# Layer 0's last sequence, item by item, between the items of layer 1

## The chip, the cores and the metric

The kernel runs on one core of a Trainium2 chip. The metric is device time in microseconds (us), as a median over runs. The engines named here are TensorE (PE, matmul; its weight load is PEld), VectorE (DVE), ScalarE (ACT), GpSimd (POOL) and the queue that issues transfers (SP). They run side by side and meet at semaphores.

## What is computed

A small audio tower over 4 sequences of 746 positions and 128 channels, in float32. With the parts that matter here:

```python
h = L0_tok(x)                                   # 5-frame window, ReLU, batch norm
h = h + L0_attn(layernorm(h))                   # layer 0: 8 heads, causal mask with every third key column off
h = h + L0_ffn(layernorm(h))                    # memory: per token 8 heads pick 8 rows each out of 16384 x 2 embeddings
h = h + L1_attn(layernorm(h))                   # layer 1: 8 heads, softmax over the 16 largest scores of 746
h = h + L1_ffn(layernorm(h))                    # 8 experts, 2 per token
```

`L0_ffn` fetches 64 rows of 1 KB for each token (a row of each table), takes the dot product with the down row, a gelu and a weight, and sums the up rows.

## The kernel before

Tokens stand in 24 tiles of 125, six to a sequence. An **item** is one head of one tile: 192 items in layer 0 and 192 in layer 1. A layer 0 item is a score matmul (L446) into bank 0 or 1 of PSUM, a masked minimum on VectorE (`mask_and_max`, L1143), an exponential on ScalarE (L822), transposes of the probabilities (L466), a copy (L854) and the matmuls with the values (L481). It works on 125 to 500 keys, 1 to 4 chunks of 125 by the tile's place in its sequence (1, 2, 3, 3, 4, 4). A layer 1 item works on all 746 keys: two score matmuls (L451 with 512 columns and L452 with 234) into two neighbouring banks, 0 and 1, one copy of both by ScalarE (`copy_scores`, L829), then `top16` on VectorE (max, replace, max, replace; from L1158 on) and an exponential (`exp_all`, L834). After eight items a tile is finished by turn, divide, back, out and add. The last 48 items of layer 1 (`alone`) use banks 0 and 1 and 6 and 7 by turns.

The memory (`L0_ffn`) runs beside both layers. GpSimd issues 64 gathers per tile (L1650), 1536 in all, in four groups of 16 into a ring of four parts in `arena`; before each group it waits for `ring_free` (L1647), which TensorE gives when it has summed that part (L598), 16 sums of a part at a time.

The order is written out by hand in **steps** k, from -10 to 200. A tile takes eight steps of the memory: `rank_step(k)` finds its rows, `mix_steps(k)` takes dots, scales (L940) and sums, the four sums of tile g in the steps 8g + 6, 8g + 7, 8g + 10 and 8g + 11. Beside these:

- In steps -10 to 54 the positions ("ticks") of layer 0's pipeline are dealt out by `ticks0(k)`. The steps -1 to 54 share what is left after tick 23 evenly.
- In steps 57 to 200 one item of layer 1 stands in each step; item n is in step 57 + n. In these steps layer 0 is done.
- After step 200 the last 48 items of layer 1 run alone, and then the experts.

```python
        ITEMS0 = TILES * B
        TICKS0 = ITEMS0 + EASY["rooted"]
            return range(TICKS_TILE1.stop + total * j // n, TICKS_TILE1.stop + total * (j + 1) // n) if j < n else range(0)
```

With 192 items the 56 steps hold 182 ticks, 3 or 4 each.

SP loads each tile's queries into one of three slots (`q_slot`) with eight transfers of 16 rows (L383), when VectorE has freed the slot, in one order for both layers.

## Time and profile before

| what | us |
|---|---|
| median of 3 runs (2993.95 to 3003.12) | 2997.84 |
| the profiled execution, its own time | 2991.97 |
| its span, first to last instruction | 2990.2 |
| first and last start of a gather | 129.9 and 2311.9 |
| first and last start of a layer 0 mask (L1143) | 65.9 and 856.4 |
| first and last start of `top16` (L1158) | 917.5 and 2383.3 |
| start of the last 48 items of layer 1 (L1189) | 2393.2 |

The table is read along the steps: the layer 0 items lie before 857, and steps 57 to 200 begin at 917.5. Times in the rows below are us from the start of the span, unless marked ns. The busy shares of a page are averages over stages with different limits, so the rows are taken by stretch.

### The profile page before, as it was taken

To read this page: it belongs to the slowest core of one execution; us is meant where nothing else is said; L and a number is where in the kernel's file an instruction comes from. 1 tells how busy PE (TensorE), PEld (TensorE's weight loads), DVE (VectorE), ACT (ScalarE), POOL (GpSimd) and SP (SyncE) were. 2 spreads that over 40 slices of the span, in tenths; PEclk is the share of its full clock that TensorE was granted. 3 is DMA by queue.
4 is the path that set the end of the run, shared out by engine and by line. 5 is a ranking of instruction groups with operands and counts; after the bars stand their busy time and mean duration, and the time that the engine had idled before them with its cause. 6 is when DMAs were issued, how large, how long until landed. Compare 5 with 4: busy or idle time off the path is not lost. (4 is left out here: it accounts for less than half of the span.)

```text
span 2990.2 us, 45320 instructions
## 1 busy us (share of the span) xinstructions
PE 2261.9 (76%) x11680; PEld 1578.8 (53%) x11680; DVE 2115.4 (71%) x8366; ACT 1533.7 (51%) x3268; POOL 1825.6 (61%) x1780
## 2 busy tenths in 40 slices
PE   4677787788867767766776676767766788889998
PEld 3445555555545556554555455555555566544444
DVE  3344545435567888887989888798886788866776
ACT  2333544445544545554555445555444466666665
POOL 0263555447667777777777777777777023346776
PEclk7788888788987888877888888888888899999999
DMA  3131222223333333333333333333333010000000
GB/s 67 28 89 50 78 78 78 68 62 99 93 92 95 105 103 104 103 101 102 104 102 103 102 103 102 104 102 104 104 101 101 3 59 3 1 1 4 7 4 7
DMA packets 91892, 217.84 MB, mean 73 GB/s; under 512 B 37664, under 2 KB 40891, under 8 KB 91397
## 3 DMA queue, kind: packets, MB, share of 16 engines
q0 software_dynamic: 73728, 201.42, 23.5%
q1 hardware_dynamic: 17503, 13.49, 1.9%
q8 instruction: 99, 1.62, 0.2%
q14 instruction: 140, 1.15, 0.1%
q10 hardware_dynamic: 422, 0.16, 0.0%
HBM read 210.35 MB, written 1.53 MB: 71 GB/s over the span
## 5 line engine op out<-in xcount | busy, mean ns | idle before, releaser
L1650 POOL DMA_INDIRECT arena<-in_tables,idx x1536 | 1508.6, 982 | 803.8 <-issue 453.9
L481 PE MATMUL psum<-att,v_b 125*17 125x125 f32 x3392 | 469.5, 287 | 64.5 <-PEq L477 64.5
L451 PE MATMUL psum<-QK,q_slot 128*125 128x512 f32 x384 | 265.2, 779 | 280.4 <-PEq L449 280.3
L940 ACT ACTIVATE arena<-arena,vals 125x128 f32<-125x128 f32 x1536 | 465.7, 391 | 10.8 <-ACTq L936 6.5
L1372 DVE CUSTOM_DVE_ANT_0 arena<-arena,xn 125x128 f32<-125x128 f32 x1536 | 340.8, 288 | 85.0 <-DMA arena<-in_tables,idx 81.6
L481 PEld LDWEIGHTS psum<-att,v_b 125*17 125x17 f32 x3392 | 316.3, 102 | 160.1 <-issue 88.0
L598 PE MATMUL psum<-arena,ident 125*125 125x128 f32 (+1 forms) x2624 | 375.9, 302 | 6.0 <-PEq L595 5.8
L834 ACT ACTIVATE att<-att,negmax 125x746 f32<-125x746 f32 x144 | 131.7, 915 | 462.6 <-ACTq L833 462.3
L598 PEld LDWEIGHTS psum<-arena,ident 125*125 125x125 f32 x2624 | 339.0, 193 | 43.8 <-issue 26.5
L1143 DVE CUSTOM_DVE_ANT_0 att<-psum,stage 125x375 f32<-125x375 f32 (+3 forms) x192 | 100.8, 526 | 349.1 <-DVEq L1140 343.6
L466 PE MATMUL psum<-ident,att 125*125 125x125 f32 x1696 | 300.0, 311 | 57.1 <-PEq L460 56.1
L466 PEld LDWEIGHTS psum<-ident,att 125*125 125x125 f32 x1696 | 280.9, 223 | 111.8 <-issue 93.0
L1666 POOL TENSOR_TENSOR att<-att 128x500 f32<-128x500 f32 x192 | 238.2, 1244 | 108.0 <-POOLq L1665 107.5
L1625 DVE TENSOR_TENSOR att<-psum,arena 128x1000 f32<-128x1000 f32 x192 | 229.0, 1198 | 98.4 <-DVEq L1624 97.5
L1095 ACT ACTIVATE att<-att,cols 128x1000 f32<-128x1000 f32 x192 | 215.8, 1128 | 113.5 <-ACTq L1094 113.3
L822 ACT ACTIVATE att<-att,negmax 125x375 f32<-125x375 f32 (+3 forms) x192 | 113.0, 589 | 267.0 <-ACTq L821 266.4
L451 PEld LDWEIGHTS psum<-QK,q_slot 128*125 128x125 f32 x384 | 69.4, 226 | 302.2 <-issue 298.4
L1660 POOL TENSOR_TENSOR att<-att,stage 125x746 f32<-125x746 f32 x48 | 78.6, 1638 | 244.4 <-POOLq L1658 244.4
L776 PE MATMUL psum<-att,arena 128*128 128x500 f32 x384 | 193.2, 585 | 11.5 <-PEq L775 11.4
L829 ACT COPY att<-psum 125x746 f32<-125x746 f32 x192 | 149.3, 778 | 90.7 <-ACTq L827 90.5
L761 PE MATMUL psum<-xT,arena 128*128 128x500 f32 x384 | 191.9, 582 | 0.0
L446 PE MATMUL psum<-QK,q_slot 128*125 128x375 f32 (+3 forms) x384 | 185.1, 569 | 0.0
(170 smaller groups left out, 3392.1 us busy)
## 6 DMA issues: line engine op xcount, KB each, us to landing
arena<-in_tables,idx POOLq DMA_INDIRECT x1536
q_slot<-QK SPq DMA_DIRECT2D x384, 7.8 KB
arena<-in_W SPq DMA_DIRECT2D x2, 2048.0 KB, 10.3
arena<-in_x SPq DMA_DIRECT2D x5, 186.5 KB
stage<-in_mask SPq DMA_DIRECT2D x1, 793.5 KB
pkwq<-in_pkwq SPq DMA_DIRECT2D x1, 512.0 KB, 13.6
pkkeys<-in_pkkeys SPq DMA_DIRECT2D x1, 512.0 KB, 14.0
out<-h_tok SPq DMA_DIRECT2D x2, 250.0 KB
```

Of the source, the lines that this page charges most:

```text
L451: pe.matmul(bank[at_bank][0:ROWS, :], lhsT, KT[:, 0:512], start=True, stop=True)
L466: ins = pe.transpose(dst, pr[n % 3][:, ROWS * c:ROWS * (c + 1)], ident[0:ROWS, 0:ROWS])
L481: ins = pe.matmul(bank[BANK_O][row:row + VW, column:column + ROWS], v_b[:, par, h, c, :], pt[n % 2][:, ROWS * c:ROWS * (c + 1)], start=(c ...
L598: ins = pe.matmul(sum_bank[:, 0:C * w], ident[0:ROWS, 0:ROWS], G[0:ROWS, c, r:r + w, C:2 * C] if w > 1 else G[0:ROWS, c, r, C:2 * C], star ...
L761: pe.matmul(bank[m % FF_RING][:, 0:GROUP], w1[:, m, :], xT[:, g * GROUP:(g + 1) * GROUP], start=True, stop=True).then_inc(z_ready, 1)
L776: pe.matmul(y_bank[g % 2][:, 0:GROUP], w2[:, m, :], g_sum[m % FF_RING], start=(m == 0), stop=(m == FCH - 1)).then_inc(chunk_done, 1)
L940: ins = act.activation(up, up, ACT.Copy, scale=vals[:, k:k + 1])
L1095: act.activation(zg[m % FF_RING], zg[m % FF_RING], ACT.Gelu, bias=col("b1", m)).then_inc(g_ready, 1)
L1372: ins = dve.tensor_tensor_reduce(down, down, xn2[:, g % 3, :], 1.0, 0.0, ALU.mult, ALU.add, xdot[:, k:k + 1])
L1625: dve.tensor_tensor(zg[m % FF_RING], bank[m % FF_RING][:, 0:GROUP].unsqueeze(1).to_broadcast([C, 2, GROUP]), gate[:, :, g * GROUP:(g + 1) ...
L1650: pool.indirect_dma_start(out=G[:, c, r, :], out_offset=None, in_=t["tables"], in_offset=bass.IndirectOffsetOnAxis(ap=idx[p][:, k:k + 1], ...
L1666: pool.tensor_tensor(g_sum[m % FF_RING], zg[m % FF_RING][:, 0, :], zg[m % FF_RING][:, 1, :], ALU.add).then_inc(gs_ready, 1)
```

## The change

Of layer 0 only the 144 items of the first three sequences stay in the ticks (`ITEMS0 = TILES * (B - 1)`); the steps -1 to 54 now share 134 ticks, 2 or 3 each. The 48 items of the last sequence go one by one into the steps from 59 on, one new item every second step, the last at step 153 (`late_item`), and each of their six tiles is finished over the next five steps (`late_tile`, in bank 5), with a square root of its own for each tile's norm.

A late item has bank 1 (`LATE`) for its scores, its transposes and its values one after another. That bank is got free thus: the layer 1 scores of an item are written in two parts, both into bank 0, and ScalarE copies the first (512 columns) before TensorE writes the second (234 columns, `s_half`); the copy of 746 columns in one is gone in steps 56 to 199. The last sequence gets its own queries and keys, values and output (`qk_late`, `v_late`, `o_late`; three more memsets at the start), layer 1 keeps two of the three query slots and the late items have the third. `W1` and `W2` are loaded one tile earlier in SP's order.

```diff
-        ITEMS0 = TILES * B
+        ITEMS0 = TILES * (B - 1)
...
+        LATE_AT = 59
+        LATE_ITEM = dict(scores=0, mask=1, exp=1, turn=1, move=2, values=2, copy=2)
+        LATE_TILE = dict(turn=0, divide=1, back=1, move=2, out=2, add=3, root=4, rooted=5)
+
+        def late_item(k, stage):
+            i, odd = divmod(k - LATE_ITEM[stage] - LATE_AT, 2)
+            return [i] if not odd and 0 <= i < TILES else []
+
+        def late_tile(k, stage):
+            i, rest = divmod(k - LATE_TILE[stage] - LATE_AT - 2 * H, 2 * H)
+            return [NT - TPB + i] if rest == 0 and 0 <= i < TPB else []
...
         @block.sync
+            for n in range(NT - TPB):
+                load_queries(n % Q_SLOTS, queries0(n // TPB), n % TPB)
+            load_queries(2, queries0(B - 1), 0)
+            for n in range(NT):
+                if n % 2 == 0 and 1 <= n // 2 - 1 < TPB:
+                    load_queries(2, queries0(B - 1), n // 2 - 1)
+                if n == NT - TPB + 2:
+                    sp.wait_ge(memory_done, 1)
+                    sp.sem_inc(memory_done, -1)
+                    sp.dma_start(w1, t["W1"]).then_inc(loaded_ffn, 16)
+                    sp.dma_start(w2, t["W2"]).then_inc(loaded_ffn, 16)
+                load_queries(n % 2, QK[:, n // TPB % 2, 0, :], n % TPB)
...
         @block.tensor
+            def scores1_part(n, part):
+
+                tile = n // H
+                KT = QK[:, tile // TPB % 2, 1, :]
+                if part == 0:
+                    lhsT = query(tile % 2, n % H)
                     pe.wait_ge(s_free, 1)
                     pe.sem_inc(s_free, -1)
-                    at_bank = s1_banks(n)
-                    pe.matmul(bank[at_bank][0:ROWS, :], lhsT, KT[:, 0:512], start=True, stop=True)
-                    pe.matmul(bank[at_bank + 1][0:ROWS, 0:T_REAL - 512], lhsT, KT[:, 512:T_REAL],
-                              start=True, stop=True).then_inc(s_ready, 1)
+                    pe.matmul(bank[s1_banks(n)][0:ROWS, :], lhsT, KT[:, 0:512], start=True, stop=True).then_inc(s_ready, 1)
+                    return
+                lhsT = q_slot[tile % 2][:, ROWS * (n % H):ROWS * (n % H + 1)]
+                if not alone(n):
+                    pe.wait_ge(s_half, 1)
+                    pe.sem_inc(s_half, -1)
+                pe.matmul(bank[s1_banks(n) + alone(n)][0:ROWS, 0:T_REAL - 512], lhsT, KT[:, 512:T_REAL],
+                          start=True, stop=True).then_inc(s_ready, 1)
+
+            def scores1(n):
+                scores1_part(n, 0)
+                scores1_part(n, 1)
...
+            def late_scores(k):
+                for n in late_item(k, "scores"):
+                    w = ROWS * chunks0[n // H]
+                    lhsT = query(2, n % H)
+                    pe.wait_ge(late_free, 1)
+                    pe.sem_inc(late_free, -1)
+                    pe.matmul(bank[LATE][0:ROWS, 0:w], lhsT, keys0(B - 1)[:, 0:w], start=True, stop=True).then_inc(late_s, 1)
+
+            def late_turn(k):
+                for n in late_item(k, "turn"):
+                    pe.wait_ge(late_p_ready, 1)
+                    pe.sem_inc(late_p_ready, -1)
+                    for c in range(chunks0[n // H]):
+                        ins = pe.transpose(bank[LATE][0:ROWS, ROWS * c:ROWS * (c + 1)],
+                                           late_p[:, ROWS * c:ROWS * (c + 1)], ident[0:ROWS, 0:ROWS])
+                    ins.then_inc(late_t, 1)
+
+            def late_values(k):
+                for n in late_item(k, "values"):
+                    h, last = n % H, chunks0[n // H] - 1
+                    row = QUAD * (h % 4)
+                    pe.wait_ge(late_pt_ready, 1)
+                    pe.sem_inc(late_pt_ready, -1)
+                    for c in range(last + 1):
+                        ins = pe.matmul(bank[LATE][row:row + VW, 0:ROWS], v_late[:, h, c, :],
+                                        late_pt[:, ROWS * c:ROWS * (c + 1)], start=(c == 0), stop=(c == last))
+                    ins.then_inc(late_o, 1)
+
+            def late_finish(k):
+                for _ in late_tile(k, "turn"):
+                    finish_turn(BANK_X, 1)
+                for _ in late_tile(k, "back"):
+                    finish_back(BANK_X, 1)
+                for _ in late_tile(k, "out"):
+                    finish_out(0, BANK_X, 1)
...
+            def tick1(n, k):
+                split = n + 1 < D_ITEMS
+                if split:
+                    scores1_part(n + 1, 0)
+                elif n + 1 == D_ITEMS:
+                    scores1(n + 1)
                 elif n == D_ITEMS:
                     pe.wait_ge(usum_free, 1)
                     take(BANK_Y)
-                    scores(1, slot1(n + 1), n + 1)
+                    scores1(n + 1)
                 if D_ITEMS <= n and n + 2 < ITEMS1:
-                    scores(1, slot1(n + 2), n + 2)
+                    scores1(n + 2)
                 if 1 <= n <= ITEMS1:
                     transposes(1, n - 1, n == 1)
+                late_values(k)
+                if split:
+                    scores1_part(n + 1, 1)
                 if 2 <= n <= ITEMS1 + 1:
-                    values(1, slot1(n - 2), n - 2, n - 2 == ITEMS1 - 1)
+                    values(1, n - 2, n - 2 == ITEMS1 - 1)
...
+                        tick1(n, k)
                 if not early:
                     sums_piece(k)
                 project_piece(k)
                 if n >= 0:
+                    late_turn(k)
+                    late_finish(k)
                     tick1_end(n, BANK_Y)
                     prepare(n, BANK_Y)
                 rank_piece(k)
+                late_scores(k)
...
         @block.scalar
+            def copy_part_scores(n, part):
+                begin, end = ((0, 512), (512, T_REAL))[part]
                 act.wait_ge(s_ready, 1)
                 act.sem_inc(s_ready, -1)
-                at_s = 512 * s1_banks(n)
-                act.copy(s1[n % 2][:, 0:T_REAL], psum[0:ROWS, at_s:at_s + T_REAL]).then_inc(s_here, 1)
+                act.copy(s1[n % 2][:, begin:end], bank[0][0:ROWS, 0:end - begin]).then_inc((s_half, s_here)[part], 1)
...
+            def late_move(k):
+                for n in late_item(k, "move"):
+                    w = ROWS * chunks0[n // H]
+                    act.wait_ge(late_t, 1)
+                    act.sem_inc(late_t, -1)
+                    act.copy(late_pt[:, 0:w], bank[LATE][0:ROWS, 0:w]).then_inc(late_pt_ready, 1)
+
+            def late_rest(k):
+                for n in late_item(k, "exp"):
+                    w = ROWS * chunks0[n // H]
+                    act.wait_ge(late_masked, 1)
+                    act.sem_inc(late_masked, -1)
+                    act.activation(late_p[:, 0:w], late_p[:, 0:w], ACT.Exp,
+                                   bias=negmax[:, 3:4], scale=-1.0).then_inc(late_p_ready, 1)
+                for n in late_item(k, "copy"):
+                    h = n % H
+                    row = QUAD * (h % 4)
+                    act.wait_ge(late_o, 1)
+                    act.sem_inc(late_o, -1)
+                    ins = act.copy(o_late[row:row + VW, h // 4, :], bank[LATE][row:row + VW, 0:ROWS])
+                    if h == H - 1:
+                        both(ins, late_free, osb_ready[LATE])
+                    else:
+                        ins.then_inc(late_free, 1)
...
+                    for _ in late_tile(k, "move"):
+                        finish_back(BANK_X, 1)
+                    for tile in late_tile(k, "root"):
+                        root(tile, tile + 1)
+                    late_move(k)
+                if n + 1 == D_ITEMS:
                     copy_scores(n + 1)
+                elif n >= -1:
+                    copy_part_scores(n + 1, 0)
                 if n >= 1:
                     move(1, n - 1)
+                if -1 <= n < D_ITEMS - 1:
+                    copy_part_scores(n + 1, 1)
+                late_rest(k)
...
         @block.vector
+            def late_mask(k):
+                for n in late_item(k, "mask"):
+                    i = n // H
+                    w = ROWS * chunks0[i]
+                    dve.wait_ge(late_s, 1)
+                    dve.sem_inc(late_s, -1)
+                    if n % H == H - 1:
+                        dve.sem_inc(slot_free[2], 1)
+                    dve.tensor_tensor_reduce(late_p[:, 0:w], bank[LATE][0:ROWS, 0:w],
+                                             mask0[:, MASK0_AT[i]:MASK0_AT[i] + w],
+                                             -SCALE0, -NEG, ALU.add, ALU.min, negmax[:, 3:4]).then_inc(late_masked, 1)
+
+            def late_finish(k):
+                for _ in late_tile(k, "divide"):
+                    finish_divide(BANK_X, 1)
+                for tile in late_tile(k, "add"):
+                    finish_add(tile, BANK_X, 1)
+                    norm_stats(tile, tile + 1)
+                for tile in late_tile(k, "rooted"):
+                    norm_root(tile, tile + 1)
...
-                    for _ in top16(n):
+                    for j, _ in enumerate(top16(n)):
+                        if j == 2:
+                            late_mask(k)
...
                     item_end(n, BANK_Y)
+                    late_finish(k)
```

Not shown: the semaphores of the turn, divide, back and out steps are doubled (`_a`, `_b`); `finish_turn`, `finish_back`, `finish_out`, `finish_divide` and `finish_add` take an argument `late` that picks them; `copy_scores` waits for two matmuls' semaphores; the score functions are renamed.

How the rows move on TensorE, first in the early steps. Before, from the turn of tile 3's normalised tokens (L557, step 14) to its first query matmuls (L565, step 15):

```order
L557 MATMUL psum<-ident,xn 128x125
L466 MATMUL psum<-ident,att 125x125 x3
L481 MATMUL psum<-att,v_b 17x125 x3
L446 MATMUL psum<-QK,q_slot 125x375
L514 MATMUL psum<-xT,a0w 128x373
L598 MATMUL psum<-arena,ident 125x256 x8
L466 MATMUL psum<-ident,att 125x125 x3
L481 MATMUL psum<-att,v_b 17x125 x3
L446 MATMUL psum<-QK,q_slot 125x375
L498 MATMUL psum<-ident,o_tok 128x125
L466 MATMUL psum<-ident,att 125x125 x3
L481 MATMUL psum<-att,v_b 17x125 x3
```

The same place after the change (L649 is the turn, L690 the sum, L519, L535 and L484 are an item's transposes, values and scores, L657 the query matmuls):

```order
L649 MATMUL psum<-ident,xn 128x125
L519 MATMUL psum<-ident,att 125x125 x2
L535 MATMUL psum<-att,v_b 17x125 x2
L484 MATMUL psum<-QK,q_slot 125x250
L690 MATMUL psum<-arena,ident 125x256 x8
L519 MATMUL psum<-ident,att 125x125 x2
L535 MATMUL psum<-att,v_b 17x125 x2
L484 MATMUL psum<-QK,q_slot 125x375
L561 MATMUL psum<-a0w,oT 125x128
L562 MATMUL psum<-rows,ones_row 125x128
L657 MATMUL psum<-x2T,pkwq 128x125 x4
```

Two ticks stand in this step where three stood, and the layer 0 items of the same step are earlier ones.

TensorE from step 74 into step 75, before (L598 are the memory's sums, L577 its ranking scores):

```order
L451 MATMUL psum<-QK,q_slot 125x512
L452 MATMUL psum<-QK,q_slot 125x234
L466 MATMUL psum<-ident,att 125x125 x6
L481 MATMUL psum<-att,v_b 17x125 x6
L598 MATMUL psum<-arena,ident 125x128 x16
L577 MATMUL psum<-pkkeys,qhT 125x128 x8
L451 MATMUL psum<-QK,q_slot 125x512
L452 MATMUL psum<-QK,q_slot 125x234
```

And after, the same steps (L495 and L501 are the two parts of the scores; L578, L589 and L571 the transposes, values and scores of late items):

```order
L495 MATMUL psum<-QK,q_slot 125x512
L519 MATMUL psum<-ident,att 125x125 x6
L501 MATMUL psum<-QK,q_slot 125x234
L535 MATMUL psum<-att,v_b 17x125 x6
L690 MATMUL psum<-arena,ident 125x128 x16
L578 MATMUL psum<-ident,stage 125x125
L669 MATMUL psum<-pkkeys,qhT 125x128 x8
L495 MATMUL psum<-QK,q_slot 125x512
L519 MATMUL psum<-ident,att 125x125 x6
L589 MATMUL psum<-stage,v_late 17x125
L501 MATMUL psum<-QK,q_slot 125x234
L535 MATMUL psum<-att,v_b 17x125 x6
```

The second score matmul now stands behind six transposes and, in every second step, behind a late item's values.

ScalarE in step 74, before (L834 is `exp_all`, L829 the copy of the scores, L857 that of the transposes, L917 the ranking's queries, L940 the memory's scaling):

```order
L834 ACTIVATE att<-att,negmax 125x746
L829 COPY att<-psum 125x746
L857 COPY att<-psum 125x750
L917 ACTIVATE qhT<-psum,cols 128x125 x4
L940 ACTIVATE arena<-arena,vals 125x128 x16
```

And after, steps 74 and 75 (L938 is `exp_all`, L933 the two parts of the scores' copy, L961 the copy of the transposes, L988, L981 and L995 a late item's exponential and copies):

```order
L938 ACTIVATE att<-att,negmax 125x746
L933 COPY att<-psum 125x512
L961 COPY att<-psum 125x750
L933 COPY att<-psum 125x234
L988 ACTIVATE stage<-stage,negmax 125x125
L1047 ACTIVATE qhT<-psum,cols 128x125 x4
L1070 ACTIVATE arena<-arena,vals 125x128 x16
L938 ACTIVATE att<-att,negmax 125x746
L967 COPY o_sb<-psum 128x250
L981 COPY stage<-psum 125x125
L933 COPY att<-psum 125x512
L961 COPY att<-psum 125x750
```

The next item's last score columns are copied behind the transposes, and a late item's exponential stands ahead of the memory's scaling.

## Rows read from the trace of the kernel before

**Rows 1.** page, whole span, busy time of each engine.

```profile
span 2990.2 us, 45320 instructions
...
PE 2261.9 (76%) x11680; PEld 1578.8 (53%) x11680; DVE 2115.4 (71%) x8366; ACT 1533.7 (51%) x3268; POOL 1825.6 (61%) x1780
```

**Rows 2.** page, 40 slices of the span: GpSimd's busy tenths, bytes moved.

```profile
POOL 0263555447667777777777777777777023346776
...
GB/s 67 28 89 50 78 78 78 68 62 99 93 92 95 105 103 104 103 101 102 104 102 103 102 103 102 104 102 104 104 101 101 3 59 3 1 1 4 7 4 7
```

**Rows 3.** windows: length, busy of PE, PEld, DVE, ACT, POOL, clock, DMA share, GB/s.

```profile
148.00:917.00 769.00, 607.61 (x2917) 412.28 (x2915) 375.47 (x2156) 353.27 (x927) 428.55 (x446) 0.85 0.28 79
300.00:850.00 550.00, 448.64 (x2181) 304.94 (x2181) 267.44 (x1545) 264.76 (x707) 311.76 (x324) 0.87 0.28 80
917.00:2323.00 1406.00, 978.45 (x6107) 773.71 (x6108) 1190.95 (x5248) 714.37 (x1757) 1066.24 (x1077) 0.84 0.36 102
```

**Rows 4.** groups by line, GpSimd, 129 to 210, 300 to 850, 960 to 2312.

```profile
L1650 POOL DMA_INDIRECT arena<-in_tables,idx x64 | 60.8, 949 | 148.7 <-POOLq L1647 130.1 <-issue 18.6
...
L1650 POOL DMA_INDIRECT arena<-in_tables,idx x324 | 311.8, 962 | 234.4 <-POOLq L1647 135.4 <-issue 98.7 <-POOLq L1644 0.3
...
L1650 POOL DMA_INDIRECT arena<-in_tables,idx x1042 | 1033.8, 992 | 319.3 <-issue 306.5 <-POOLq L1647 10.7 <-POOLq L1644 2.1
```

**Rows 5.** GpSimd's waits, 266 to 960: total, times, longest.

```profile
POOL arena L1650 <- POOLq L1647: 206.7, 22, 55.2
```

**Rows 6.** windows, instructions of line 1143 alone, two neighbouring stretches.

```profile
688.00:740.00 52.00, 5.75 (x32) 0.80 0.34 94
612.00:688.00 76.00, 10.90 (x32) 0.91 0.24 70
```

**Rows 7.** groups by line, TensorE, 300 to 850.

```profile
L446 PE MATMUL psum<-QK,q_slot 128*125 128x375 f32 (+3 forms) x264 | 128.9, 574 | 0.0
L481 PE MATMUL psum<-att,v_b 125*17 125x125 f32 x768 | 116.8, 292 | 37.2 <-PEq L477 37.2
L466 PE MATMUL psum<-ident,att 125*125 125x125 f32 x384 | 74.7, 306 | 26.2 <-PEq L460 25.7
```

**Rows 8.** groups by line, VectorE, 300 to 850.

```profile
L1143 DVE CUSTOM_DVE_ANT_0 att<-psum,stage 125x375 f32<-125x375 f32 (+3 forms) x132 | 71.2, 540 | 228.8 <-DVEq L1140 223.6 <-issue 3.0 <-PE psum L446 1.9
L1143 DVE DVE_READ_ACCUMULATOR2_ANT negmax<- 125x1 f32 x132 | 10.9, 83 | 0.0
L1113 DVE BATCH_NORM_STATS2 stats<-h_tok 125x6 f32<-125x128 f32 x24 | 5.0, 278 | 0.5 <-DVEq L1105 0.5
L1201 DVE TENSOR_TENSOR o_tok<-psum,o_rec 125x128 f32<-125x128 f32 x17 | 5.0, 291 | 2.9 <-DVEq L1105 0.5
```

**Rows 9.** groups by line, VectorE, 960 to 2312.

```profile
L1372 DVE CUSTOM_DVE_ANT_0 arena<-arena,xn 125x128 f32<-125x128 f32 x1040 | 232.4, 288 | 71.8 <-DMA arena<-in_tables,idx 71.8
L1158 DVE MAX8 m<-att 125x8 f32<-125x746 f32 x132 | 123.4, 935 | 48.5 <-DVEq L1149 43.6 <-ACT att L829 4.1 <-DVEq L1105 0.5
```

**Rows 10.** groups by line, ScalarE, 960 to 2312.

```profile
L834 ACT ACTIVATE att<-att,negmax 125x746 f32<-125x746 f32 x131 | 119.8, 914 | 425.6 <-ACTq L833 425.2 <-issue 0.3
L829 ACT COPY att<-psum 125x746 f32<-125x746 f32 x131 | 101.5, 775 | 75.7 <-ACTq L827 75.5
L806 ACT ACT_TABLE_LOAD x4 | 5.1, 1283 | 16.8 <-ACTq L805 16.8
```

**Rows 11.** timeline around one short step: the copy, then its reader.

```profile
1218.53 0.78 ACT L829 COPY att<-psum 125x746 f32<-125x746 f32 x1 [0.56 <-ACTq L827]
...
1221.16 0.93 DVE L1158 MAX8 m<-att 125x8 f32<-125x746 f32 x1
```

**Rows 12.** groups by line, TensorE, 960 to 2312.

```profile
L451 PE MATMUL psum<-QK,q_slot 128*125 128x512 f32 x264 | 191.0, 813 | 256.7 <-PEq L449 256.7
L452 PE MATMUL psum<-QK,q_slot 128*125 128x234 f32 x264 | 95.6, 452 | 0.0
```

**Rows 13.** the loads of queries, 917 to 2300: shortest, median, longest ns.

```profile
L383 SPq DMA_DIRECT2D q_slot<-QK x124: 507/589/1612, 917.0 to 2149.8; - x124
```

168 lines of the change are left out of this document (90 added, 78 removed).

## The prediction

> **What bounds the kernel now.** I read the page from the top and then the trace by stretch. The shares of the whole span name no bound: TensorE 76%, VectorE 71%, GpSimd 61% [rows 1]. The slices show two stretches. GpSimd is busy for about 5 tenths up to slice 9 and for 7 from slice 10 to 30, with 100 GB/s and more [rows 2]. That is the change from the layer 0 items to the layer 1 items.
>
> In the later stretch GpSimd sets the time. From 960 to 2312 it issued 1042 gathers. Each took 992 ns, and of its idle time 306.5 us is issue between gathers and only 12.8 us is waiting for a semaphore [rows 4]. So a gather comes every (1033.8 + 319.3) / 1042 = 1.30 us, and the eight gathers of a step make 10.4 us. The window from 917 to 2323 [rows 3] holds the 136 steps from step 57 on, 10.3 us each. GpSimd there has no gap that a faster engine could close.
>
> In the early stretch it is the other way round. The window from 148 to 917 holds the 58 steps from step -1 to 56 in 769 us, 13.3 us each [rows 3]. Eight gathers of 962 ns with their issue (98.7 us for 324) need 8 x 1.27 = 10.1 us. The rest is waiting: 135.4 us for `ring_free` between 300 and 850 [rows 4], and 206.7 us from 266 to 960, of which the first, 55.2 us, ended at 265 and lies ahead of that stretch [rows 5]. So 151.5 us of GpSimd's time after 266 is waiting for TensorE's sums. TensorE is busy for 448.6 of 550 us there, VectorE for 267.4 and ScalarE for 264.8 [rows 3], and VectorE's largest wait, 223.6 us, is for TensorE's scores [rows 8]. That the layer 0 items set this pace, and not the memory's own work, is shown by two neighbouring stretches with 16 items each (32 instructions of line 1143, two for each item). Items of 1 and 2 chunks took 52 us, 3.25 each, and items of 4 chunks took 76 us, 4.75 each [rows 6]. That is 0.60 us per chunk, near the 0.195 + 0.304 us that a chunk costs TensorE in transposes and values (74.7 and 116.8 us over 384 chunks) [rows 7].
>
> **The change, part by part.**
>
> *Removed: 48 layer 0 items from the early steps*, so 134 ticks in 56 steps where there were 182: 2.39 per step in place of 3.25. An item's price comes from TensorE's rows over 132 items: scores 128.9, values 116.8, transposes 74.7, together 320.4 us or 2.43 each. The waits that belong to items, 37.2 before the values and 25.7 before the transposes, add 62.9 / 132 = 0.48 [rows 7]. That is 2.91 us. I leave out two terms of opposite sign and about 0.2 us each, the overlap of the groups and the matmuls at the end of a tile. 48 x 2.91 = 140 us. From below the price is 2.43 less 10% for overlap, 2.2 us or 105 us in all. From above it is the whole time per item, 550 / 132 = 4.17 us, which gives 200 us, but GpSimd's pace caps that: 151.5 us of waiting after 266, and ahead of it 8 steps with 0.86 tick less at 2.91 us, 20 us, together 172 us.
>
> *Light tiles.* Where the items have 1 or 2 chunks, the thinner steps would fall below GpSimd's 10.1 us. 16 such items fill 6.7 steps then, 67 us of gathers. On the engines they need their 52 us and the memory's own work of 1.8 more steps, at (4.17 - 2.91) x 3.25 = 4.1 us each, 59 us. So up to 8 us are not to be had at each of three such places. The ring lets the engines run ahead by about a step, which gives part of it back. I take 2 each, 6 us, out of 0 to 24.
>
> *Added: 48 late items in the steps 59 to 153.* VectorE gets a mask of 0.54 + 0.083 us for each [rows 8], 29.9 us, and at a tile's end seven short operations like the 0.28 and 0.29 us of L1113 and L1201, 6 x 7 x 0.29 = 12.2 us. That is 42 us. The cover is its waiting for gathers, 71.8 us in 132 steps [rows 9], so 52 us in 95 steps. About 10 us of it is left, and if the cover were gone every microsecond added would count. TensorE gets 2.43 us an item, 117 us. It is busy for 978 of 1406 us [rows 3] and waits 256.7 us for the scores' turn alone [rows 12]. ScalarE gets three operations, each shorter than 0.91 us (L834), at most 131 us, and it waits 425 us ahead of L834 [rows 10].
>
> *A fuller VectorE slows the gathers a little.* They take 949 ns alone, 962 with VectorE at 49% and 992 at 85% [rows 3, 4], so 83 ns for the whole of VectorE. 42 us more in some 985 is 4 points, 3.5 ns on 760 gathers, 3 us. With 1 us for the rest I book 4 us.
>
> *The split scores, in all 144 shared steps.* What is late is the last 234 columns. In place of a copy of 0.78 us [rows 10] ScalarE copies 512 columns (about 0.53 by columns), then the transposes (750 columns, like 0.78), then the rest (0.25, or 0.78 as the upper bound). So the scores are whole some 0.8 to 1.3 us later. Behind the new wait (`s_half`) on TensorE stand the values and the sums, and behind these GpSimd's ring. The cover is the time from the end of the copy to its reader. In a short step the copy ended at 1219.31 and VectorE began to read at 1221.16, 1.85 us later [rows 11]. I take nothing for it. With this cover gone the price is TensorE's second part, 2 x 0.45 us [rows 12], and a copy of up to 0.78 us, 1.7 us a step.
>
> *Square roots.* Six tiles take one each where one served the sequence. A root and the way back to the exponential are two table loads of 1283 ns [rows 10], so five more pairs are 12.8 us of ScalarE, which is busy for 51% of that stretch. I take nothing. The Trainium skill (ScalarE: Activation LUTs, What ACT_TABLE_LOAD costs) speaks against the change here: it puts a drain of about 1380 ns behind each load, some 2.66 us a switch, and by it the five pairs would be 27 us. On the path, the row's price would make the forecast 13 us longer and the page's 27 us.
>
> *Loads and the rest.* A late tile's queries are eight loads at 0.59 us [rows 13], 4.7 us of SP. They can start when the tile before has had its last mask, and they are wanted at the end of the next step, some 10 us on. Uncovered they would cost five times 4.7 us. Layer 1's two slots leave each load seven steps. The three new memsets lie before the first input is there. The tail after the last gather, from 2312 to the end, is not touched.
>
> **The sum.** 140 - 6 - 4 = 130 us off the profiled execution's own 2991.97 us gives 2862. The median shown is 5.9 us above that execution, and on its scale the forecast is 2868 us. I expect the early steps at about 11 us and the later ones at 10.4.
>
> **The rivals.**
>
> *GpSimd is the bound everywhere.* The items take more of the early idle time with them than I priced. 4.75 and 3.25 us an item speak for it, TensorE's 82% against it. The cap gives 172 - 4 = 168 us, 2830 us. 0.20.
>
> *The later steps pay.* VectorE has 10 us left in 95 steps. Late masks or the split scores add half a microsecond a step, 48 us, and the result is 2916 us. For it: VectorE at 85%. Against it: its waits are for gathers, and they are spread over the stretch. 0.17.
>
> *The split scores set the step (slower).* The round trip TensorE, ScalarE, TensorE, ScalarE stands ahead of `top16` and nothing covers it: 144 x 1.7 = 245 us, less 130, which is 3113 us. It decides from 130 / 144 = 0.90 us a step on. TensorE stays busy in several steps running, so the margin may be smaller in some. The margin of 1.85 us speaks against it. 0.06.
>
> *The change doesn't do what it says.* The early steps keep their length because the memory's own chain sets them, and 4 us are lost: 3002 us. The two stretches of 16 items speak against it [rows 6]. 0.05.
>
> **How the numbers follow.** The forecast has 0.52, with a range of its own from 2838 (item price 3.5 us) to 2895 (2.2 us and the light tiles in full). A measurement here can tell 0.3%, 9 us. Faster by more than that are the forecast and the first two rivals, 0.89; within it is the last, 0.05; slower is the third, 0.06. The range from 2826 to 2916 takes in both of the faster rivals.
>
> **What would show it.** In the profile after: step 57 begins near 790 (917.5 - 130). GpSimd's waits for `ring_free` fall from 206.7 to some 60 us, the first long one apart. Its gathers stay back to back from then to the last, which starts near 2182. VectorE's waiting for gathers falls from 71.8 to some 30 us. The distance from the last gather to the end stays at 678 us. The forecast is wrong if GpSimd waits for the ring in the later stretch, or if VectorE waits for the scores' copy (ahead of the max in `top16`) by more than the 44 us of now.

## The result, and the profile after

The changed kernel takes 2915.2 us (median of 4 runs, 2907.45 to 2933.85) beside 2998.27 us of the kernel before on the same chip: a ratio of 0.9732, 95% interval 0.9683 to 0.978. Measured again with more runs it was 2930.18 us (6 runs) beside 2992.7 (11 runs), 0.9786 [0.9763, 0.981]. By these two ratios the change makes the kernel 64 to 80 us faster, and the forecast was 130.

The page after, whole span (core 0): the head, and some of the slices that answer to [rows 1] and [rows 2].

```profile
span 2912.3 us, 45932 instructions
...
PE 2259.9 (78%) x11680; PEld 1537.7 (53%) x11680; DVE 2115.2 (73%) x8379; ACT 1580.4 (54%) x3469; POOL 1820.4 (63%) x1780
...
POOL 0164756664777777777777777777774023356776
```

The number of TensorE's instructions is the same and its busy time is too (2261.9 and 2259.9). The work has only moved. GpSimd's tenths in slices 4 to 8 went from 5, 5, 5, 4, 4 to 7, 5, 6, 6, 6. Its run of slices at 7 tenths ends with slice 29 now, where it ended with slice 30.

Two instructions mark the stretches: the first maximum of `top16` (line 1158 before, 1298 after), which starts for the first time in step 57, and the gathers. Of before and then of after: the count, shortest, median and longest duration in ns, then the first and last start.

```profile
L1158 DVE MAX8 m<-att x144: 924/937/940, 917.5 to 2383.3; 125x8 f32<-125x746 f32 x144
L1650 POOL DMA_INDIRECT arena<-in_tables,idx x1536: 940/946/2140, 129.9 to 2311.9; - x192
```

```profile
L1298 DVE MAX8 m<-att x144: 924/939/940, 816.1 to 2302.2; 125x8 f32<-125x746 f32 x144
L1820 POOL DMA_INDIRECT arena<-in_tables,idx x1536: 940/946/2139, 127.6 to 2226.9; - x192
```

Step 57 came 101.4 us earlier, where some 130 were forecast (790 us), and the last gather 85.0 us. From the start of step 57 to that of step 201 it took 1475.7 us before and 1495.7 after. From there to the end it was 597.0 and 600.5. The second profile of the changed kernel has 823.2, 1498.8 and 603.3. I use the means of all profiled kernels below that share the stretch: step 57 at 814.2 (eight kernels, 807.1 to 823.2), 1500.5 us to step 201 (eight, 1495.7 to 1505.9) and 602.3 us to the end. So the early steps gave 103 us, the later ones lost 25, and the rest lost 5: 73 us.

The windows after that answer to [rows 3], same columns.

```profile
148.00:816.00 668.00, 510.55 (x2368) 350.03 (x2367) 346.51 (x2028) 302.15 (x816) 423.94 (x443) 0.83 0.31 89
816.00:2237.00 1421.00, 1065.31 (x6652) 792.28 (x6652) 1217.64 (x5384) 810.35 (x2060) 1063.89 (x1078) 0.89 0.35 102
```

In the early stretch TensorE was busy for 607.6 us before and for 510.6 now. That is 97 us less for 48 items, 2.02 each, where I had priced 2.43. The rest of the stretch, what is not busy, is 161 and 157 us. The waits per item that I had priced at 0.48 us did shrink, but others took their place. TensorE's waits after, 148 to 816 (total, times, longest):

```profile
PE psum L606 <- PEq L458: 49.4, 18, 6.4
PE psum L535 <- PEq L531: 28.3, 14, 3.2
PE psum L519 <- PEq L513: 23.6, 14, 6.9
PE psum L627 <- PEq L458: 13.5, 1, 13.5
```

The values (L535) wait 28.3 us, and 44.7 before; the transposes (L519) 23.6, and 30.9 before; together 24 us less. The projections (L606) wait 49.4, and 41.9 before. The first layer 1 projection (L627) waits 13.5 for VectorE (`conv_ready`), where it waited 2.5 before. This is the change-over between the layers, and the kernel before stood there too, under other lines: 7.2 us before the turn (L428), 7.2 before a layer 0 output (L506) and these 2.5. GpSimd's waits for the ring, 266 to 860, which answer to [rows 5], its later gathers, 816 to 2230 [rows 4], and VectorE's later groups and two waits, 860 to 2230 [rows 9]:

```profile
POOL arena L1820 <- POOLq L1817: 88.2, 14, 18.0
```

```profile
L1820 POOL DMA_INDIRECT arena<-in_tables,idx x1078 | 1064.5, 987 | 348.3 <-issue 318.8 <-POOLq L1817 28.6 <-POOLq L1814 0.9
```

```profile
L1535 DVE CUSTOM_DVE_ANT_0 arena<-arena,xn 125x128 f32<-125x128 f32 x1042 | 232.7, 286 | 40.2 <-DMA arena<-in_tables,idx 40.2
L1298 DVE MAX8 m<-att 125x8 f32<-125x746 f32 x132 | 123.5, 936 | 43.2 <-DVEq L1289 38.6 <-ACT att L933 3.2 <-DVEq L1245 0.5
L1362 DVE CUSTOM_DVE_ANT_0 stage<-psum,stage 125x375 f32<-125x375 f32 (+3 forms) x47 | 24.1, 513 | 13.8 <-DVEq L1359 13.8
...
DVE h_tok L1567 <- DVEq L1564: 20.4, 14, 4.8
```

VectorE's wait for gathers fell from 71.8 to 40.2, near the 30 forecast, and its wait ahead of the first maximum fell from 43.6 to 38.6. That sum alone would say that the split scores' copy is never late; the kernels with the split alone, below, say otherwise. VectorE's wait for the memory's last sum (L1567) is 20.4 us, where it was 4.2. And GpSimd no longer stays back to back. From step 57 on it waits 18.7 us for the ring in pieces of 1.4 to 5.8 us, at 1303, 1389, 1475, 1812, 1853 and 1899; before, one piece of 0.9 us was the longest. (The 28.6 of the row above and the 10.7 of [rows 4] hold many short pieces too.) These are waits for TensorE's sums and not for indices: where such a wait stands ahead of a tile's first gather, early or late, the tile's indices (L1496) had been written 8 us or more before it ended. Four waits for a late mask (L1362), 13.8 us, stand in the same steps as a layer 1 projection.

### The profile page after: what moved, and what is told of

It is laid out like the page before. It is cut to its first block and busy times, and to the rows that moved or that the text cites. A ratio compares the mean times of both kernels' runs of the same rounds, so it can differ in the third digit from the quotient of the medians.

```text
span 2912.3 us, 45932 instructions
## 1 busy us (share of the span) xinstructions
PE 2259.9 (78%) x11680; PEld 1537.7 (53%) x11680; DVE 2115.2 (73%) x8379; ACT 1580.4 (54%) x3469; POOL 1820.4 (63%) x1780
## 5 line engine op out<-in xcount | busy, mean ns | idle before, releaser
L535 PE MATMUL psum<-att,v_b 125*17 125x125 f32 x3120 | 453.6, 298 | 34.1 <-PEq L531 34.1
L1070 ACT ACTIVATE arena<-arena,vals 125x128 f32<-125x128 f32 x1536 | 462.4, 389 | 15.6 <-ACTq L1066 10.7
L535 PEld LDWEIGHTS psum<-att,v_b 125*17 125x17 f32 x3120 | 302.9, 106 | 157.6 <-issue 96.2
L690 PE MATMUL psum<-arena,ident 125*125 125x128 f32 (+1 forms) x2624 | 371.3, 300 | 7.8 <-PEq L687 7.7
L690 PEld LDWEIGHTS psum<-arena,ident 125*125 125x125 f32 x2624 | 335.8, 192 | 44.9 <-issue 29.6
L519 PEld LDWEIGHTS psum<-ident,att 125*125 125x125 f32 x1560 | 250.0, 217 | 168.2 <-issue 160.5
L938 ACT ACTIVATE att<-att,negmax 125x746 f32<-125x746 f32 x144 | 131.7, 914 | 361.0 <-ACTq L937 354.4
L495 PE MATMUL psum<-QK,q_slot 128*125 128x512 f32 x384 | 240.4, 712 | 95.7 <-PEq L494 95.5
L1836 POOL TENSOR_TENSOR att<-att 128x500 f32<-128x500 f32 x192 | 238.3, 1245 | 109.6 <-POOLq L1835 108.7
L519 PE MATMUL psum<-ident,att 125*125 125x125 f32 x1560 | 267.2, 306 | 47.4 <-PEq L513 47.1
L1283 DVE CUSTOM_DVE_ANT_0 att<-psum,stage 125x375 f32<-125x375 f32 (+3 forms) x144 | 75.6, 526 | 268.4 <-DVEq L1280 267.8
L501 PE MATMUL psum<-QK,q_slot 128*125 128x234 f32 x384 | 135.1, 437 | 163.8 <-PEq L500 162.8
L920 ACT ACTIVATE att<-att,negmax 125x375 f32<-125x375 f32 (+3 forms) x144 | 84.6, 588 | 211.9 <-ACTq L919 211.7
L933 ACT COPY att<-psum 125x512 f32<-125x512 f32 (+1 forms) x288 | 134.9, 468 | 109.2 <-ACTq L932 106.7
L501 PEld LDWEIGHTS psum<-QK,q_slot 128*125 128x125 f32 x384 | 67.8, 209 | 219.9 <-issue 219.7
## 6 DMA issues: line engine op xcount, KB each, us to landing
pkkeys<-in_pkkeys SPq DMA_DIRECT2D x1, 512.0 KB, 13.9
```

What stands on the lines that cost most here:

```text
L495: pe.matmul(bank[s1_banks(n)][0:ROWS, :], lhsT, KT[:, 0:512], start=True, stop=True).then_inc(s_ready, 1)
L501: pe.matmul(bank[s1_banks(n) + alone(n)][0:ROWS, 0:T_REAL - 512], lhsT, KT[:, 512:T_REAL], start=True, stop=True).then_inc(s_ready, 1)
L519: ins = pe.transpose(dst, pr[n % 3][:, ROWS * c:ROWS * (c + 1)], ident[0:ROWS, 0:ROWS])
L535: ins = pe.matmul(bank[BANK_O][row:row + VW, column:column + ROWS], v_n[:, h, c, :], pt[n % 2][:, ROWS * c:ROWS * (c + 1)], start=(c == 0) ...
L690: ins = pe.matmul(sum_bank[:, 0:C * w], ident[0:ROWS, 0:ROWS], G[0:ROWS, c, r:r + w, C:2 * C] if w > 1 else G[0:ROWS, c, r, C:2 * C], star ...
L1070: ins = act.activation(up, up, ACT.Copy, scale=vals[:, k:k + 1])
```

## The experiments

Times are medians. "Step 57" is the first start of the first maximum in the kernel's profile, "57 to 201" as above. Each ratio is to the kernel before on the same chip. The last column sums GpSimd's single waits for the ring of 0.8 us and more, from 148 us on. Each step mark comes from one profiled execution.

| kernel | us | ratio, 95% interval | step 57 | 57 to 201 | ring waits before / after step 57 |
|---|---|---|---|---|---|
| before | 2998 | 1 | 917.5 | 1475.7 | 205.0 / 0.9 |
| changed | 2915.2 | 0.9732 [0.9683, 0.978] | 816.1 | 1495.7 | 109.6 / 18.7 |
| after_again | 2930.2 | 0.9786 [0.9763, 0.981] | 823.2 | 1498.8 | 112.2 / 23.5 |
| no_late_whole | 2896.7 | 0.9664 [0.9646, 0.9681] | 818.2 | 1476.8 | 112.4 / 0.9 |
| no_late_split | 2905.6 | 0.9702 [0.968, 0.9724] | 809.9 | 1482.1 | 103.5 / 6.5 |
| before_split | 3004.4 | 1.002 [1.0009, 1.0032] | 917.6 | 1482.6 | 204.8 / 5.7 |
| three_tiles_left | 2950.6 | 0.9855 [0.9834, 0.9876] | 866.5 | 1479.2 | 160.7 / 2.1 |
| nine_tiles_left | 2869.7 | 0.9585 [0.9564, 0.9606] | 783.7 | 1485.3 | 80.5 / 0 |
| after_scores_first | 2921.6 | 0.9746 [0.9726, 0.9765] | 814.8 | 1502.4 | 105.0 / 24.7 |
| after_add_later | 2922.2 | 0.977 [0.9748, 0.9792] | 810.6 | 1502.4 | 103.3 / 29.3 |
| after_mask_later | 2929.4 | 0.9792 [0.9768, 0.9817] | 812.2 | 1513.0 | 102.7 / 40.5 |
| after_roots | 2922.2 | 0.9753 [0.9734, 0.9773] | 813.4 | 1502.7 | 105.3 / 31.2 |
| after_gap | 2933.8 | 0.98 [0.9782, 0.9819] | 807.1 | 1513.2 | 99.0 / 40.8 |
| after_gap_roots | 2930.1 | 0.9782 [0.9761, 0.9804] | 815.9 | 1509.6 | 105.5 / 38.7 |
| after_extra_matmul | 2925.2 | 0.9779 [0.9763, 0.9796] | 817.2 | 1497.6 | 106.7 / 26.7 |
| after_three_extra | 2944.8 | 0.9841 [0.9824, 0.9859] | 842.6 | 1499.8 | 130.1 / 29.1 |
| after_light_values | 2911.3 | 0.9727 [0.9709, 0.9745] | 804.4 | 1502.5 | 98.1 / 27.0 |
| after_extra_max | 2961.0 | 0.9891 [0.9872, 0.991] | 865.8 | 1505.9 | 157.5 / 34.1 |
| after_max_behind | 2953.3 | 0.9863 [0.9831, 0.9896] | 843.1 | 1502.7 | 136.1 / 23.7 |
| after_extra_copy | 2938.1 | 0.9809 [0.9788, 0.983] | 825.5 | 1500.6 | 116.2 / 23.6 |

### The parts of the change alone

**no_late_whole** and **no_late_split.** The last sequence's layer 0 attention is left out, with whole and with split scores.

```
 def late_item(k, stage):
-    return [i] if not odd and 0 <= i < TILES else []
+    return []
 def tick1(n, k):
-    split = n + 1 < D_ITEMS
+    split = False                  # no_late_whole alone, with whole copies
```

> The changed kernel with the last sequence's layer 0 attention left out altogether (its 48 items, their tile ends, their square roots) and the layer 1 scores copied whole again, as before the change. The early steps are those of the changed kernel, the later ones those of the kernel before. My theory: the early gain is the 101 us that the changed kernel has at the first top16 (917.5 against 816.1), and the 22 us that it loses between there and the end come from the late work alone. Then step 57 begins at 816 and the span is 2990.2 - 101.4 = 2889 us. Rival: the later steps lose their time whatever stands in them (because the early stretch ended sooner or the order of loads changed), and the span stays near 2912 us.

> The same with the last sequence's layer 0 attention left out, but with the layer 1 scores in two parts as in the changed kernel. My theory: the split is hidden where GpSimd sets the pace, and shows only in the eight steps after the last gather, where nothing else bounds: 4 us, a span of 2893 us, and no waiting for ring_free after 900. Rival: the split is what makes the later steps longer; then the span is near 2910 us.

**before_split.** The kernel before, with the scores' second part behind the transposes, in the first part's bank.

```
-    pe.matmul(bank[at_bank + 1][0:ROWS, 0:T_REAL - 512], ...).then_inc(s_ready, 1)
...
     transposes(1, n - 1, n == 1)
+    if split:
+        scores1_rest(slot1(n + 1), n + 1)
```

> The kernel before with one edit: the layer 1 scores of the shared steps in two parts through one bank. Layer 0 and everything else stay. My theory: 4 us slower than before, 2994 us of span, all of it after the last gather. Rival, the one with the round trip on the path: 0.1 us or more a step, 15 us and more, with waiting ahead of the first max of top16 well over the 58 us of before.

The split costs 5.3 us from step 57 to 201 without late items and 6.9 us in the kernel before, and 0.2% of the whole in the second pair. In the first pair the medians are 8.9 us apart. So it is not nothing, and it is far from the 1.7 us a step of the slower rival. The cost is in the three projection blocks: the eight steps from 97, 145 and 193 on are each 3 to 6 us longer, and the other steps together give 4 to 8 us back. I had expected it behind the last gather alone. The copy is late there, as the slower rival said. VectorE's waits ahead of the first maximum, all 144 of them together, go from 58.3 us to 73.6 in the kernel before, and from 56.8 to 67.1 without late items. Of before_split:

```profile
  DVEq L1171: 73.6, 78
```

TensorE's groups of the split kernel, 960 to 2312, show the new cover being used: the first part now waits 157.1 us for its turn, where it waited 256.7 [rows 12].

```profile
L451 PE MATMUL psum<-QK,q_slot 128*125 128x512 f32 x263 | 182.0, 780 | 157.1 <-PEq L450 157.1
```

The late items cost the rest. From 1482.1 to the mean of 1500.5 it is 18 us for 48 items, and ring waits go from 6.5 to some 25 us. The early gain is the same with the late items (814.2) and without (818.2, 809.9).

**three_tiles_left** and **nine_tiles_left.** The split and the late items are out; 24 and 72 items leave the early steps where the change moves 48.

```
-ITEMS0 = TILES * (B - 1)
+ITEMS0 = TILES * (B - 1) + 3 * H      # nine_tiles_left: - 3 * H
```

> The kernel before with only the last three tiles of layer 0 (24 items, of 3 and 4 chunks) left out, the rest of the last sequence in the early steps; whole score copies. It asks how the early gain grows with the items. Linear theory: the price of an item is the same for the first and the last one taken away, 101 us / 48 = 2.1 us at the mean of 2.83 chunks and 0.5 us more for a chunk, so 2.5 us for these, 60 us, and step 57 begins at 857. Saturation theory: the first items are worth my 2.9 us (3.3 for these heavier ones) and GpSimd's pace cuts the rest, so 79 us, 838.

> Layer 0 attention of the last nine tiles left out (72 items) and with it the projection of the last sequence; whole score copies. 24 items (60 us) and one of three projections (about 31 us of TensorE's matmuls and waits) less than in no_late_whole, where step 57 began at 818. If nothing but the engines' work set the early pace it would begin at 727. If GpSimd's pace is the cap that I named, its waiting for the ring goes from 112 us to near the first wait of some 25 us, and step 57 begins near 735. If the memory's own chain of steps is the floor (the rival that would also explain the small gain), it begins above 780 and GpSimd still waits for 70 us and more.

The first 24 items (the tiles with the most chunks) gave 51.0 us, 2.1 each; the next 24, the light ones, 866.5 - 818.2 = 48.3 us, 2.0 each. By the ratios it is 43 and 57 us. The linear theory had 60 for the heavy ones, which would leave 41 for the light. So the price does not depend on the chunks as TensorE's rows would have it (transposes and values are more than half of them). A third group, with a projection that leaves too, gave only 34.5 us more, although GpSimd still waits 80.5 us there. That is what the expectation gave to its rival, a floor from the memory's own chain of steps (above 780, with 70 us of waits and more). So the price is no constant, and it falls long before GpSimd's cap. Which link of that chain sets the floor, no run shows.

### Attempts to win the later loss back

**after_scores_first**, **after_add_later**, **after_mask_later.** In projection steps the late scores go ahead of the projection; the value addition of the memory goes behind the first maximum; the late mask and exponential go later in the step.

```
 tick1(n, k)
+if projecting1(k):
+    late_scores(k)
...
-if u == MIX_LAST:
+if u == MIX_LAST and not late_add:
     pk_add(g)
...
-if j == 2:
+if j == 4:
     late_mask(k)
```

> The changed kernel with one edit: in the steps in which layer 1 projects a sequence (101 to 104 and 149 to 152) TensorE writes a late item's scores before the projection and the ranking and not behind them. VectorE waited 13.8 us for late scores at four places there. If TensorE's order in these steps is the cause of the later loss, most of these waits go and the last gather starts 8 to 12 us earlier, a span of 2900 to 2904 us. Rival: TensorE then waits for ScalarE's late copy and the time only moves; 2912 us.

> The changed kernel with one edit: in the later steps VectorE adds the memory's sum one piece later, behind the first max of top16 and not at the start of the step, where it waited for TensorE's last sum (27 us over the later steps, 10 before the change). If TensorE's lateness reaches VectorE there and so the ring, the later steps get 10 to 15 us shorter and the time about 2903 us. Rival: the late item's own work on VectorE is the cost, and nothing moves by more than 4 us.

> The changed kernel with one edit on three engines: a late item's mask stands behind the second replacement of top16, its exponential behind the memory's scaling and its transposes at the end of TensorE's step, so that each has more time for what it waits for. If late scores and a held up TensorE are what the late items cost beyond VectorE's work, the waiting of 14 us ahead of the masks goes and the time is 2900 to 2905 us. Rival: ScalarE and TensorE are then held up at the end of the step, and it is 2915 us or more.

None is faster than the changed kernel: the ratios lie between its two, 0.9732 and 0.9786, or are not told from the second. In the first the waits for a late mask are gone and the wait ahead of the first maximum is longer instead. The last takes longer in the later stretch, 1513.0 us from 57 to 201. A wait on VectorE that is moved away comes back at its neighbour.

**after_roots**, **after_gap**, **after_gap_roots.** Three groups of square roots instead of six; no late item in the projection block of step 145.

```
+ROOTS = {20: (18, 21), 22: (21, 23), 23: (23, 24)}
...
+GAPS = (999, 145)
...
+def late_step(i):
+    k = LATE_AT + 2 * i
+    k += 12 * (k >= GAPS[0])
+    return k + 12 * (k >= GAPS[1])
```

> The changed kernel with the square roots of the last sequence's six norm groups in layer 1's steps taken in three groups instead (tiles 18 to 20, 21 and 22, 23), the same work otherwise. A square root costs ScalarE a table load of 1.283 us ahead of it and another one ahead of the next exponential; the changed kernel's trace has 23 loads at the root's line and 10 at the layer-1 exponentials where the kernel before has 18 and 5. Theory of the forecast: the loads lie in ScalarE's idle time, and the time stays within 4 us of the changed kernel's 2915. Rival: each pair of loads delays the step it stands in by 2.6 us, so that three pairs fewer give back some 8 us, 2907, and the blocks of steps with a root get shorter by 2 to 3 us each.

> The changed kernel with the late items' schedule stopped for 12 steps at step 145, where the third sequence's layer-1 projection stands: the last items run in steps 157 to 165 instead of 145 to 153, and what follows them 12 steps later. Late items then meet only one projection block. Theory: a late item costs most where a projection is in the same steps (the waits for the late mask at steps 101 to 104 and 149 to 152, 2.2 and 4.9 us in the second block); the block of steps 145 to 152 falls from 97.7 to about 94 us, the ring waits of 1812, 1853 and 1899 (10.1 us) fall to some 5, and steps 57 to 201 take 1490 instead of 1495.7; the median comes to 2910. Rival: the late items cost the same wherever they stand, and it stays at 2915 within 3 us.

> Both of the last two edits: the late items held back for 12 steps at the projection of step 145, and three square root groups instead of six. It is the candidate for a kernel that beats the changed one. If both edits give what their theories say at best (5 and 8 us), 2902; if the loads are hidden and only the gap helps, 2910; if neither helps, 2915.

The six table loads less gave nothing (1502.7 us from 57 to 201, inside the spread of the unedited stretch), as forecast. The gap did what it was meant to in its own block: steps 145 to 160 took 173.2 us instead of 179.0. But steps 161 to 176 took 183.2 instead of 161.9. There the late tile's end now meets the rank queries. TensorE's and GpSimd's waits of after_gap, 1935 to 2125:

```profile
PE psum L661 <- PEq L462: 19.1, 3, 9.2
...
POOL arena L1824 <- POOLq L1821: 19.0, 7, 13.9
```

The queries (L661) wait up to 9.2 us at once for bank 5, which a late tile's end uses too. The sums stand behind them in TensorE's queue, and GpSimd waits 13.9 us for a part of the ring (at 2027.8, ahead of the third group of a tile, for which its indices had long been there). So a late item's price depends on what shares its steps, and here the end of a late tile was the dearest part.

### What an early item's price is made of

The next six kernels keep the changed kernel and add or take one kind of work in the early steps, items 21 on.

**after_extra_matmul** and **after_three_extra.**

```
 if n + 1 < ITEMS0:
+    for _ in range(3 if n >= 20 else 0):      # once in after_extra_matmul
+        pe.matmul(s0_bank[(n + 1) % 2][0:ROWS, 0:ROWS], ident[:, 0:ROWS], ident[:, 0:ROWS],
+                  start=True, stop=True)
     scores0(n + 1)
```

> The changed kernel with one superfluous TensorE operation in 123 of the early steps (items 21 to 143): a 125x125 product of the identity, written into the score bank ahead of the scores, which overwrite it. The output is unchanged. It asks how much of a TensorE operation reaches the time in the stretch up to step 57. An operation of that shape took 0.28 to 0.34 us in the changed kernel's trace (the transposes of 125x125 0.316), so 123 of them add some 38 us to TensorE's busy time. Theory A, on which the forecast rested: TensorE is the bound there and every added or removed microsecond counts in full: step 57 comes 38 us later than 816, at 854, and the median is some 2950, unless a part is paid back by shorter GpSimd waits later (18.7 us of them). Theory B, which the runs so far suggest: operations overlap by a tenth and TensorE's granted clock rises as it gets fuller, so that step 57 comes only 25 to 31 us later. Rival: the time is set by chains through ScalarE and VectorE and TensorE has room of its own: under 12 us later.

> The changed kernel with three superfluous TensorE operations ahead of the scores of 123 early items instead of one (369 in all, 125x125 of the identity, output unchanged). One an item moved step 57 from 816 to 817 us, although the operations took some 0.5 us each in the trace. Theory R (TensorE has room and its clock rises as it gets fuller): the room, 150 us of waits in the early stretch, is used up and the third operation counts: step 57 comes 30 to 70 us later than 816. Theory C (the chain scores, mask, exponential, transposes sets the step, and an operation that stands ahead of the scores is in it): in full, 369 x 0.3 to 0.5 us, 110 to 180 us later. Theory N (TensorE hardly counts): under 15 us later.

**after_again** (no edit) and **after_light_values.**

```
-last = n_chunks(layer, n) - 1
+last = 0 if layer == 0 and n > 20 else n_chunks(layer, n) - 1
```

> The changed kernel itself once more, with nothing edited, so that the kernels built from it are compared on one chip and with a narrower interval than [0.9683, 0.978]. Expected: 0.975 of the kernel before, 2917 us, step 57 at 807 to 818, as the kernels with the same early steps had it.

> The changed kernel with one of the value products of an early item kept and the others left out from item 21 on (the output then lacks most of layer 0's attention of the first three sequences). In the changed kernel's trace a values operation has two records of 0.306 us, and items have 3.2 of them on average in the stretch 300 to 750, so 2.2 fewer are 1.35 us an item less, some 160 us of summed TensorE time over 123 items. If TensorE's busy time is the price, step 57 comes 120 to 160 us earlier than 816, unless GpSimd, which still waits 110 us in that stretch, takes over as the limit at some 710. If VectorE, ScalarE or the chain between the engines sets the pace, step 57 comes under 40 us earlier. In between: TensorE sets it in some of the steps.

**after_extra_max** and **after_max_behind.**

```
+if 20 < n < 140:
+    dve.max(m16[:, n % 2, 0:8], s0_bank[n % 2][0:ROWS, 0:w])
 dve.tensor_tensor_reduce(sm0[n % 3][:, 0:w], s0_bank[n % 2][0:ROWS, 0:w], mask0[...], ...).then_inc(s_masked, 1)
```

(In after_max_behind it stands behind the last line and reads `mask0`.)

> The changed kernel with one superfluous VectorE operation in the early steps, a maximum over an item's scores ahead of the mask that reads the same scores (items 21 to 139, 119 of them; its result is used by nobody). By the mask over the same columns it takes 0.3 to 0.7 us, some 0.55, or 65 us in all. If VectorE's queue or the chain scores, mask, exponential, transposes sets the pace, step 57 comes 45 to 65 us later than 816. If TensorE sets it and VectorE's idle time (it is busy 346 of 668 us there) hides the operation, under 15 us later.

> The changed kernel with the superfluous maximum of VectorE on items 21 to 139 again, of the same width, but behind the mask's signal and over the mask's own table, so that the exponential doesn't wait for it. Ahead of the mask it moved step 57 from 816 or 823 (two runs of the changed kernel) to 866. If VectorE's queue is the limit (an operation costs its time wherever it stands), step 57 comes at 855 to 870 again. If the chain scores, mask, exponential, transposes is, the operation now lies beside ScalarE's and TensorE's part of it and step 57 comes at 815 to 835.

**after_extra_copy.**

```
+if n > 20:
+    act.copy(pt[n % 2][:, 500:750], bank[BANK_PT][0:ROWS, 0:250])
 act.copy(pt[n % 2][:, 0:w], bank[BANK_PT][0:ROWS, 0:w]).then_inc(pt_ready, 1)
```

> The changed kernel with one superfluous copy of ScalarE on each early item from 21 on: 250 columns of the transposes' bank, into columns that no early item reads, just ahead of the copy that the values wait for. By the copies of 250 columns in the changed kernel's trace it takes some 0.35 us, 123 of them 43 us. The values of an item stand a whole item behind its transposes, so by the theory that the chain scores, mask, exponential, transposes sets the pace this copy has room of its own, apart from the exponentials that queue behind it: step 57 under 15 us later. If ScalarE's queue is the limit, or the copy is in the chain, 30 to 45 us later.

What was added, by the sum of its records in each trace, against what step 57 moved from the mean of 814.2. The last column is the share once more, by the whole kernel's time: the difference of the ratio to after_again's, times 2993 us. An operation of TensorE in float32 has two records, which my expectation for after_extra_matmul had overlooked. The products left out are 246, not the 270 of the expectation.

| kernel | added | step 57 moved | share | us by the ratios, share |
|---|---|---|---|---|
| after_extra_matmul | TensorE, 246 records, 86.9 us | +3.0 | 0.03 | -2, 0 |
| after_three_extra | TensorE, 738 records, 228.8 us | +28.4 | 0.12 | +16, 0.07 |
| after_light_values | TensorE, 246 x 2 x 0.306 = 150 us less | -9.8 | 0.07 | -18, 0.12 |
| after_extra_copy | ScalarE, 123 copies, 44.5 us | +11.3 | 0.25 | +7, 0.15 |
| after_max_behind | VectorE, 119 maxima, 64.5 us | +28.9 | 0.45 | +23, 0.36 |
| after_extra_max | VectorE, 119 maxima, 65.6 us | +51.6 | 0.79 | +31, 0.48 |

The step marks of kernels with equal early steps differ by up to 9 us from their mean, so the first and the third row are not told from nothing by them alone, and the ratios are good to some 9 us (12 for after_max_behind). The mark of after_extra_max comes from the slowest of its five executions, 2976.2 us beside a median of 2961.0, so its 0.79 is an upper value. So the rival of after_extra_matmul (under 12 us) held, theory R of after_three_extra just below its 30 to 70 us, and for after_light_values and after_extra_copy the case with the small number. The medians of one chip agree with the order: against after_again (2930.2), after_light_values is 19 us faster, after_three_extra 15 slower and after_extra_max 31 slower. The windows 148 to 816 of after_light_values, after_extra_matmul and after_three_extra, in this order, show what TensorE did with the work:

```profile
148.00:816.00 668.00, 490.79 (x1904) 324.07 (x1905) 353.42 (x2058) 308.30 (x833) 433.17 (x452) 0.76 0.32 91
```

```profile
148.00:816.00 668.00, 520.71 (x2603) 368.95 (x2601) 345.72 (x2028) 301.73 (x814) 426.06 (x445) 0.86 0.31 90
```

```profile
148.00:816.00 668.00, 539.68 (x3023) 402.74 (x3023) 334.87 (x1953) 290.40 (x781) 408.55 (x426) 0.89 0.30 86
```

From 1904 to 3023 records the busy time only goes from 490.8 to 539.7 us, with the changed kernel's 510.6 in between, while the granted clock goes 0.76, 0.83, 0.86, 0.89. With the clock every other operation changes its length. The early scores, 300 to 750, in after_light_values and then in after_three_extra:

```profile
L484 PE MATMUL psum<-QK,q_slot 128*125 128x375 f32 (+3 forms) x172 | 95.9, 646 | 0.0
```

```profile
L484 PE MATMUL psum<-QK,q_slot 128*125 128x375 f32 (+3 forms) x172 | 71.3, 498 | 0.0
```

The same scores take 646 ns in a mean record when TensorE has less to do, 602 in the changed kernel, and 498 when it has more. So a part of what is taken from TensorE is given back by its clock, and a part of what is added is paid by it. The rest of the added work went into its waits: those before the transposes, 23.6 us in the changed kernel, are 15.1 with three extra operations. The Trainium skill (TensorE: Matmul & The Clock Gate, the part on the clock gate) says that the chip grants the clock by how busy TensorE has been; these rows agree with it.

VectorE is the other way round. It is busy for 346.5 of the 668 us, and still an operation there counts by 0.4 to 0.5 of its time behind the mask's signal and by 0.5 to 0.8 ahead of it, several times what TensorE's counts by. So VectorE's queue matters although half of its time is free. Whether the place ahead of the signal, in the chain from the scores over the mask to the exponential, costs more is only suggested: the marks say 52 against 29 us, the ratios 31 against 23, which their intervals don't separate. Neither theory of after_max_behind holds alone: 843 lies between their ranges.

## Why the prediction missed

**What bounded the two stretches**: right in its direction. Fewer items made the early steps shorter, 13.3 us each before and 668 / 58 = 11.5 after (11 forecast), and GpSimd's waits for the ring fell by 95 us. But 88.2 us of them are left from 266 on, where some 60 were forecast. The later steps stayed near GpSimd's pace: 10.25 us each before and 10.42 after (1500.5 / 144). The 10.4 of the forecast is too coarse to show the 25 us between these.

**The item price**, 2.91 us times 48 = 140, is the step that failed first. It is 103 / 48 = 2.15 us in the changed kernel and 2.0 to 2.1 in the two kernels with items left out, under my lower bound of 2.2. It failed in its reason, too. I took TensorE for the bound because it was busy for 82% of the stretch and because the two stretches of 16 items differed by 0.60 us a chunk [rows 6], and let a removed microsecond of its work count in full. The runs show that TensorE's work alone counts by about a tenth there, since its clock and its waits take up the rest. By that weight the 2.43 us are 0.25. The mask, 0.62 us [rows 8], by the 0.48 to 0.79 of after_extra_max is 0.3 to 0.5, and ScalarE's move of 0.46 us by the 0.25 of after_extra_copy 0.1. An exponential of 0.6 us, which I didn't test, would be as much as the mask if it counts alike. That makes 1.0 to 1.4 us of the 2.15, an estimate. What the rest is stays open: an item that leaves takes its work on all engines with it, and the weights of single edits need not add up. Nor is 2.15 a constant, as nine_tiles_left shows. That the trace's sum came as near as it did is then partly chance.

**The waits that belong to items**, 0.48 each: they fell by the 24 us priced (48 x 0.48 = 23), and 20 came back under other lines: 8 at layer 0's projections, 5 at the ranking's queries (L657), 3 at the sums (L690), the rest at the change-over. A wait that is priced away must be given a next one that is late.

**Light tiles**: the 6 us can't be read apart. The light items gave as much as the heavy ones, 48.3 and 51.0 us, so the loss that I feared there was small, and the 0.60 us a chunk of [rows 6] didn't show either.

**Added late items**, 4 us: they are 18 us. I had compared sums, 42 us of VectorE's work with a cover of 52. The cover was used (71.8 to 40.2), but it lies in other steps than the projections and the tiles' ends, where masks wait for TensorE, and GpSimd for TensorE's sums. I had named GpSimd's ring waits as the sign of it, and they are there, 18.7 us.

**Split scores**, 0 us: they are 5 to 7 us to step 201, in the projection blocks. The margin of 1.85 us that I read in a short step [rows 11] didn't hold in these. My sign for it, VectorE's wait ahead of the first maximum, stays under its 44 us in the changed kernel (38.6). With the split alone it shows: over the window of [rows 9] it goes from 43.6 to 55.6 us in before_split. What hides it in the changed kernel is open.

**Square roots**, 0 us: held. In the changed kernel's trace there are 52 table loads of 1283 ns, ten more than before, and three groups fewer changed nothing. The timeline of one of them, ScalarE alone:

```profile
1259.21 1.28 ACT L904 ACT_TABLE_LOAD   x1 [7.72 <-ACTq L903]
1260.51 0.21 ACT L904 ACTIVATE std<-std 125x6 f32<-125x6 f32 x1
```

The root starts at 1260.51, at the load's end. The Trainium skill (ScalarE: Activation LUTs, What ACT_TABLE_LOAD costs) adds a drain of some 1380 ns to each load. Its 1283 ns for the load are what the trace has; the drain is on neither side. Behind each of the 52 loads ScalarE's next instruction starts 11 to 12 ns after its end, and at 29 of them the load starts under 20 ns after the instruction ahead of it.

**The tail**, untouched: it is 5 us longer from step 201 on in the mean of eight profiles, 602.3 beside 597.0. no_late_whole is at 600.7 and the kernel before with split scores at 596.9, so most of it is there without the late items and without the split. What makes it, no run isolates. From the last gather to the end it is 685.4 us, where 678 were forecast.

**The sum**: 140 - 6 - 4 = 130 became 103 - 25 - 5 = 73. Of the rivals, "the later steps pay" (2916 us) came nearest in time, by half of its mechanism: 25 us and not 48, with an item price that was too high doing the other part. So its closeness to 2915.2 is luck. The range of the forecast has a wrong sum: its far end, 2.2 us an item with the light tiles in full, is 105 - 24 - 4 = 77 us and gives 2921, not 2895. Even there the price of an item and the later loss would have been wrong. GpSimd's cap was not reached (it waits 109.6 us in the early steps still), the split scores don't set the step, and the change does what it says, though the memory's own chain, which the last rival named, may be what flattens the gain from the third group of items.

Among the versions that do all of the work none beats the changed kernel. The late items' 18 us are what is left to gain, and four ways of placing them differently kept that cost or raised it.

## What to carry to other kernels

An engine's busy share is no price for its work. Before a removal is costed by it, put a harmless operation into the same place: here 123 of them on a 76% busy engine moved the time by next to nothing, and 119 on a half idle one moved it by 31 us. Cover has to be counted in the steps where the added work stands, not as a sum over the stretch; what is cheap in 130 steps is paid in the few that are full already.

## What the hardware showed that I had not expected

- The granted TensorE clock followed the work in it: 0.76, 0.83, 0.86 and 0.89 for 1904, 2368, 2603 and 3023 matmul records in 668 us, 0.78 in the early steps of nine_tiles_left, and from 0.84 to 0.89 in the later stretch that got the late items. These are means between the two levels of 1.2 and 2.4 GHz. The same early scores took 646, 602, 530 and 498 ns in a mean record.
- VectorE's gathered-row products and GpSimd's gathers did not mind the late items: 286 and 288 ns, and 987 and 992 ns. The 3 us that I had set for slower gathers did not show.
- The mark of step 57 spread by 16 us (807.1 to 823.2) over eight kernels with the same early steps, and by 7 over two profiles of one program (816.1, 823.2), so an edit in the early steps needs the mean of several profiles or the medians.
